# Rotary attention: values by 32x32 blocks of probabilities, and the division on the outputs

### Which function is being tuned?

```python
h = h + _L1_attn_ref(_layernorm(h, axis=-1), L1_attn_qkv_w, L1_attn_qkv_b, L1_attn_proj_w, L1_attn_proj_b)
...
    qkv = (x @ qkv_w.T + qkv_b).reshape(B, S, 3, NUM_HEADS, HEAD_DIM)
    q, k, v = (qkv[:, :, 0], qkv[:, :, 1], qkv[:, :, 2])
    q = _rope(q).transpose(0, 2, 1, 3)
    k = _rope(k).transpose(0, 2, 1, 3)
    v = v.transpose(0, 2, 1, 3)
    scores = jnp.einsum('bhqd,bhkd->bhqk', q, k) / math.sqrt(HEAD_DIM)
    weights = jax.nn.softmax(scores, axis=-1)
    context = jnp.einsum('bhqk,bhkd->bhqd', weights, v)
    context = context.transpose(0, 2, 1, 3).reshape(B, S, H)
    return context @ proj_w.T + proj_b
```

### What does the change do?

The unnormalised probabilities are turned by one VectorE transpose of 128x384, which turns each 32x32 block in its place. The value matmul takes each block as its stationary operand, 48 of them a tile (4 sequences x 12 heads), and gives outputs by tokens, with the sum of the probabilities as a 17th column, from a column of ones in V. VectorE inverts the sums and multiplies the outputs, TensorE turns them with two transposes, and the projection takes two chunks of 96 with the bias in a 97th row. GpSimd's division goes, and so does VectorE's sum. `QK` has two buffers instead of one, and the lags and the order of the stages on each engine are new.

```diff
--- before.py
+++ after.py
         sb = lambda name, shape: mem.enter_context(nc.sbuf_tensor(f"a1_{name}", shape, F32))
         XN, XT = sb("xn", [P, 2, D]), sb("xt", [C + 1, 2, NC, P])
         by_cos, by_sin = sb("by_cos", [P, 2, 2 * D]), sb("by_sin", [P, 2, 2 * D])
-        QK, QKT = sb("qk", [P, 2 * HEADS, HP]), sb("qk_t", [P, 2, 2 * HEADS, HP])
-        PB = sb("probs_blocks", [P, 2, HEADS, P])
-        V, SC = sb("v", [P, 5, HEADS, HP]), sb("scores", [P, 3, HEADS, 32])
-        top, total = sb("top", [P, HEADS]), sb("total", [P, 2, HEADS])
-        OT = sb("o_t", [P, 2, 3, P])
+        QK, QKT = sb("qk", [P, 2, 2 * HEADS, HP]), sb("qk_t", [P, 2, 2 * HEADS, HP])
+        VW = 17
+        V, SC, PT = sb("v", [P, 5, HEADS, VW]), sb("scores", [P, 3, HEADS, 32]), sb("probs_t", [P, 2, HEADS, 32])
+        top, total = sb("top", [P, HEADS]), sb("total", [P, HEADS])
+        O, OT = sb("o", [P, 2, HEADS, 16]), sb("o_t", [C + 1, 2, NC, P])
...
-        inverse_ready, divided = k.count("a_inverse_ready"), k.count("a_divided")
         probs_ready, pv_in = k.count("a_probs_ready"), k.count("a_pv_in")
+        o_ready, o_turned = k.count("a_o_ready"), k.count("a_o_turned")
...
-                pool.memset(QK[:, :, :], 0.0)
-                pool.memset(V[:, :, 1:HEADS, 16:HP], 0.0)
-                pool.memset(V[:, :, 0, 17:HP], 0.0)
-
-                pool.memset(V[:, :, 0, 16:17], 1.0).then_inc(zeros_ready.sem, 1)
+                pool.memset(QK[:, :, :, :], 0.0)
+                pool.memset(V[:, :, :, 16:VW], 1.0).then_inc(zeros_ready.sem, 1)
 
...
                 def rotate(t):
                     pool.wait_ge(turned_in.sem, turned_in.after(t + 1))
-                    if t >= 1:
-
-                        pool.wait_ge(qkt_ready.sem, qkt_ready.after(t))
-                    pool.tensor_tensor(QK[:, :, 0:16], heads(by_cos[:, t % 2, :]), heads(by_sin[:, t % 2, :]), ALU.add).then_inc(rotated.sem, 1)
-
-                def divide(t):
-                    pool.wait_ge(inverse_ready.sem, inverse_ready.after(t + 1))
-                    s = SC[:, t % 3, :, :]
-                    pool.tensor_tensor(s, s, total[:, t % 2, :].unsqueeze(2).broadcast_to([P, HEADS, 32]), ALU.mult).then_inc(divided.sem, 1)
-
-                in_stages(k, (2, add_rows), (0, lambda t: take(t) if t >= 4 else None), (11, divide), (6, normalise), (8, rotate),
-                          (18, lambda t: then.normalise(pool, t)))
+                    if t >= 2:
+
+                        pool.wait_ge(qkt_ready.sem, qkt_ready.after(t - 1))
+                    pool.tensor_tensor(QK[:, t % 2, :, 0:16], heads(by_cos[:, t % 2, :]), heads(by_sin[:, t % 2, :]), ALU.add).then_inc(rotated.sem, 1)
+
+                in_stages(k, (2, add_rows), (0, lambda t: take(t) if t >= 4 else None), (6, normalise), (9, rotate),
+                          (19, lambda t: then.normalise(pool, t)))
 
...
                         pe.wait_ge(ot_ready.sem, ot_ready.after(t))
                     for h in range(HEADS):
-                        g, j = h // 4, h % 4
-                        last = pe.matmul(ps[32 * j:32 * j + 32, 4, g * P:(g + 1) * P], V[:, t % 5, h, :], PB[:, t % 2, h, :], start=True, stop=True)
+                        for b in range(B):
+                            rows = slice(32 * b, 32 * b + 32)
+                            last = pe.matmul(ps[rows, 4, VW * h:VW * (h + 1)], PT[rows, t % 2, h, :], V[rows, t % 5, h, :], start=True, stop=True)
                     last.then_inc(pv_in.sem, 1)
+
+                def turn_out(t):
+                    pe.wait_ge(o_ready.sem, o_ready.after(t + 1))
+                    for c in range(NC):
+                        last = pe.transpose(ps[0:C, 4, (2 + c) * P:(3 + c) * P], O[:, t % 2, 6 * c:6 * c + 6, :].rearrange("p h d -> p (h d)"), k.ident[:, :])
+                    last.then_inc(o_turned.sem, 1)
 
                 def project(t):
                     pe.wait_ge(ot_ready.sem, ot_ready.after(t + 1))
                     if t >= 1:
                         pe.wait_ge(added.sem, added.after(t))
-                    for g in range(3):
-                        last = pe.matmul(ps[:, 6, 0:D], OT[:, t % 2, g, :], w["wo"][:, g, :], start=(g == 0), stop=(g == 2))
+                    for c in range(NC):
+                        r = C + 1 - c
+                        last = pe.matmul(ps[:, 6, 0:D], OT[0:r, t % 2, c, :], w["wo"][0:r, c, :], start=(c == 0), stop=(c == NC - 1))
                     last.then_inc(out_in.sem, 1)
 
...
-                in_stages(k, (10, scores), (7, turn), (19, lambda t: then.turn(pe, t)), (8, qkv), (13, project),
-                          (20, lambda t: then.values(pe, t)), (12, values))
+                in_stages(k, (11, scores), (13, values), (14, project), (7, turn), (20, lambda t: then.turn(pe, t)),
+                          (21, lambda t: then.values(pe, t)), (13, turn_out), (8, qkv))
 
             @block.scalar
             def _(act):
                     act.copy(XT[0:C, t % 2, :, :], ps[0:C, 0, 0:NC * P]).then_inc(xt_ready.sem, 1)
 
                 def spread_out(t):
-                    act.wait_ge(pv_in.sem, pv_in.after(t + 1))
+                    act.wait_ge(o_turned.sem, o_turned.after(t + 1))
                     if t >= 2:
                         act.wait_ge(out_in.sem, out_in.after(t - 1))
-                    act.copy(OT[:, t % 2, :, :], ps[:, 4, 0:3 * P]).then_inc(ot_ready.sem, 1)
+                    act.copy(OT[0:C, t % 2, :, :], ps[0:C, 4, 2 * P:4 * P]).then_inc(ot_ready.sem, 1)
 
 
...
-                in_stages(k, (7, spread_x), (19, lambda t: then.spread(act, t)), (8, values), (10, exps),
-                          (20, lambda t: then.keep(act, t)), (12, spread_out), (2, by_fours(lambda g: norm.root(act, g))),
-                          (13, by_fours(lambda g: then.norm.root(act, g))))
+                in_stages(k, (3, by_fours(lambda g: norm.root(act, g))), (15, by_fours(lambda g: then.norm.root(act, g))), (9, values), (7, spread_x),
+                          (20, lambda t: then.spread(act, t)), (21, lambda t: then.keep(act, t)), (11, exps), (13, spread_out))
 
             @block.vector
             def _(dve):
                 dve.memset(XT[C:C + 1, :, :, :], 1.0)
-                dve.memset(PB[:, :, :, :], 0.0).then_inc(fixed_ready.sem, 1)
+                dve.memset(OT[C:C + 1, :, :, :], 1.0).then_inc(fixed_ready.sem, 1)
                 dve.wait_ge(fixed_ready.sem, fixed_ready.after(1))
...
-                def sums(t):
+                def turn_probs(t):
                     dve.wait_ge(exped.sem, exped.after(t + 1))
                     if t >= 2:
-                        dve.wait_ge(divided.sem, divided.after(t - 1))
-                    k.dve(dve, dve.tensor_reduce(total[:, t % 2, :], SC[:, t % 3, :, :], AX.X, ALU.add))
-                    dve.reciprocal(total[:, t % 2, :], total[:, t % 2, :]).then_inc(inverse_ready.sem, 1)
-
-                def turn_probs(t):
-                    dve.wait_ge(divided.sem, divided.after(t + 1))
+                        dve.wait_ge(pv_in.sem, pv_in.after(t - 1))
+                    dve.transpose(PT[:, t % 2, :, :].rearrange("p h m -> p (h m)"), SC[:, t % 3, :, :].rearrange("p h m -> p (h m)")).then_inc(probs_ready.sem, 1)
+
+                def normalise_out(t):
+                    dve.wait_ge(pv_in.sem, pv_in.after(t + 1))
                     if t >= 2:
-                        dve.wait_ge(pv_in.sem, pv_in.after(t - 1))
-                    for b in range(B):
-                        rows = slice(32 * b, 32 * b + 32)
-                        last = dve.transpose(PB[rows, t % 2, :, rows], SC[rows, t % 3, :, :])
-                    last.then_inc(probs_ready.sem, 1)
+                        dve.wait_ge(o_turned.sem, o_turned.after(t - 1))
+                    o = ps[:, 4, 0:HEADS * VW].rearrange("p (h v) -> p h v", v=VW)
+                    k.dve(dve, dve.reciprocal(total[:, :], o[:, :, 16]))
+                    dve.tensor_tensor(O[:, t % 2, :, :], o[:, :, 0:16], total[:, :].unsqueeze(2).broadcast_to([P, HEADS, 16]), ALU.mult).then_inc(o_ready.sem, 1)
 
...
-                    dve.transpose(QKT[:, t % 2, :, :].rearrange("p h d -> p (h d)"), QK[:, :, :].rearrange("p h d -> p (h d)")).then_inc(qkt_ready.sem, 1)
+                    dve.transpose(QKT[:, t % 2, :, :].rearrange("p h d -> p (h d)"), QK[:, t % 2, :, :].rearrange("p h d -> p (h d)")).then_inc(qkt_ready.sem, 1)
 
...
-                in_stages(k, (11, sums), (12, turn_probs), (3, by_fours(lambda g: norm.invert(dve, g))),
-                          (14, by_fours(lambda g: then.norm.invert(dve, g))), (9, turn_qk), (10, shift), (8, rotate), (13, add), (2, note_rows),
-                          (21, by_fours(lambda g: then.scores(dve, g))))
+                in_stages(k, (9, rotate), (12, turn_probs), (13, normalise_out), (11, shift), (3, by_fours(lambda g: norm.invert(dve, g))),
```

(6 more changed lines are left out.)

### Where does the old version spend its time?

One profiled execution on the slowest core, in us unless ns is written; L12 is line 12 of the kernel. 1 busy time (PEld: TensorE's weight loads), 2 busy tenths in 40 slices (PEclk: granted clock), 3 DMA queues, 4 the chain that ended last, 5 costly groups with the idle time before them and its releaser, 6 DMA issues. The chain is left out here.

```text
span 1309.2 us, 20063 instructions; the slowest of 8 cores (1289.7 to 1309.2 us)
## 1 busy us (share of the span) xinstructions
PE 904.1 (69%) x7468; PEld 747.4 (57%) x7468; DVE 817.6 (62%) x2138; ACT 413.4 (32%) x935; POOL 274.1 (21%) x287
## 2 busy tenths in 40 slices
PE   3167675472399926887788789997878888970028
PEld 1034444372399924666566479996856777950027
DVE  1663799865044325999579749983747973128973
ACT  1143675411122201333322155442316433221012
POOL 0011444422300045543200104430220220000000
PEclk9665886685599966989799699995869895985558
DMA  7206000014300074000000000000000007000000
GB/s 191 66 8 172 1 2 1 1 27 176 110 22 22 20 187 119 13 2 3 1 1 2 1 1 2 2 1 1 1 1 1 1 1 228 1 2 0 0 0 7
DMA packets 23063, 45.63 MB, mean 35 GB/s; under 512 B 7506, under 2 KB 18759, under 8 KB 22167
## 3 DMA queue, kind: packets, MB, share of 16 engines
q1 hardware_dynamic: 21432, 41.21, 11.3%
q0 software_dynamic: 1536, 3.15, 0.8%
HBM read 37.27 MB, written 7.08 MB: 34 GB/s over the span
## 5 line engine op out<-in xcount | busy, mean ns | idle before, releaser
L1992 DVE STREAM_TRANSPOSE a_probs_blocks<-a_scores 32x384 f32<-32x384 f32 x128 | 72.9, 569 | 9.0 <-POOL a_scores L1872 7.5
L635 PE MATMUL psum<-f_xt_slot,f_slot_w 97*128 97x128 f32 (+1 forms) x552 | 68.1, 281 | 0.0
L635 PEld LDWEIGHTS psum<-f_xt_slot,f_slot_w 97*128 97x128 f32 (+1 forms) x552 | 66.1, 197 | 0.5 <-ACT f_xt_slot L666 0.5
L802 PE MATMUL psum<-a_probs_t,a_values 128*32 128x128 f32 x48 | 3.0, 421 | 83.3 <-DVE a_probs_t L786 83.3
L1889 PE MATMUL psum<-a_w,a_xt 97*128 97x384 f32 (+3 forms) x128 | 48.4, 541 | 8.1 <-DVE a_probs_blocks L2026 8.0
L701 DVE TENSOR_TENSOR f_y<-psum,f0b_w 128x192 f32<-128x192 f32 x23 | 8.2, 358 | 67.8 <-PE psum L647 67.8
L802 PEld LDWEIGHTS psum<-a_probs_t,a_values 128*32 128x32 f32 x48 | 2.1, 165 | 84.0 <-issue 84.0
L647 PE MATMUL psum<-f_slot_w,f_hidden 128*128 128x192 f32 x276 | 48.5, 326 | 0.0
L881 DVE BATCH_NORM_STATS2 bn_stats<-residual 128x6 f32<-128x192 f32 x100 | 35.9, 360 | 17.4 <-POOL residual L1174 14.4
L1900 PE MATMUL psum<-identity,a_qn 128*128 128x128 f32 x96 | 18.9, 349 | 39.4 <-POOL a_qn L1862 39.4
L1889 PEld LDWEIGHTS psum<-a_w,a_xt 96*128 96x128 f32 (+1 forms) x128 | 29.8, 253 | 25.9 <-issue 21.3
(11 more groups left out here) (504 smaller groups left out, 2645.0 us busy)
## 6 DMA issues: line engine op xcount, KB each, us to landing
f0a_w<-in_f0a_w SPq DMA_DIRECT2D x1, 5376.0 KB, 24.9
f0b_w<-in_f0b_w SPq DMA_DIRECT2D x1, 5376.0 KB, 18.5
tok_x<-in_tok_x SPq DMA_DIRECT2D x4, 896.0 KB, 12.8
f_w<-in_f_w SPq DMA_DIRECT2D x1, 3584.0 KB
f2late_w<-in_f2late_w SPq DMA_DIRECT2D x1, 3072.0 KB, 11.3
routed_x<-zeros SPq DMA_DIRECT2D x1, 2208.0 KB, 8.4
routed_y<-f_y SPq DMA_DIRECT2D x23, 96.0 KB, 1.6
f_x_sorted<-routed_x SPq DMA_DIRECT2D x2, 768.0 KB, 8.2
```

What stands on the lines that cost most here:

```text
L635: last = pe.matmul(ps[:, 2 + 2 * (s % 2) + f // HALF, f % HALF * P:(f % HALF + 1) * P], w1s[0:r, s % RING, c, f * P:(f + 1) * P], XT[0:r, ...
L1992: last = dve.transpose(PT[out_rows, t % 2, :, rows], SC[rows, t % 3, :, 32 * c:32 * c + 32])
```

### How fast was the old version?

| | before |
|---|---|
| time, median of 3 runs (lowest to highest) | 1317.38 us (1315.42 to 1343.63) |
| profiled execution: its own time | 1311.3 us |
| profiled execution: span of the slowest core | 1309.2 us |
| spans of all cores | 1289.7 to 1309.2 us |
| PE busy | 904.1 us (69%) |
| DVE busy | 817.6 us (62%) |
| ACT busy | 413.4 us (32%) |
| POOL busy | 274.1 us (21%) |

### Did it help?

New time over old: 1.0108, so slower.

The changed kernel takes 1323.64 us (median of 17 runs; 17 runs of the kernel before, beside them: 1310.40 us). The ratio is 1.0108, 95% interval 1.0081 to 1.0135: slower by about 14 us, where 13 us less were forecast. The ratio leaves out the executions of either kernel in which the cores of one die were granted a lower clock and took some per cent longer. The profiled execution took 1327.23 us, its slowest core's span is 1325.3 us (before: 1311.3 and 1309.2).

A forecast was written before the change was run, and what follows sets the result against it. VectorE sets the pace, with TensorE close behind bounding some nine rounds after the change. Gains of 8 + 13 = 21 us, less about 3 for depth and 5 for lower clock, leave 13 us: 1304 us, range 1293 to 1317.

The forecast's parts named there:

- VectorE's relief: Rotary attention tiles: VectorE saves 0.55 for the sum and 1.67 on transposes, pays 0.35 for the multiplication: 1.9 us a tile.
- 30 had been forecast: VectorE's saving of 1.9 us a tile, taken over 16 tiles: 30 us, not all of which reach the end.
- The floor of 6.1 us for TensorE's round: Some nine rounds beside the next layer's tiles: TensorE's 6.0 us at full clock plus about 0.1 us bounds each round.
- 21 had been forecast: Gain before charges: 8 us from some nine TensorE-bound rounds plus 13 us from seven where VectorE stays the limit.
- a charge of 5 us for the clock: Rounds at the lower clock, which are TensorE's, were taken to cost 5 us of the gain.
- 0.9 us a round: Gain claimed for each of some nine rounds with the next layer's tiles alongside, where TensorE limits.
- The step that failed: TensorE's value stage: 24 value matmuls become 96 passes shaped like the scores', taking 1.02 us.
- TensorE gains about 0.1 us: TensorE's work per round grows about 0.1 us: value swap, two transposes at about 0.42 us, a third of projection's 1.14 saved.
- One more step in the pipeline's depth: At the pipeline's ends, one further step was claimed to cost about 3 us.
- The opposite case: Small value passes and lower clock make TensorE's rounds 8.7 us, not 7.1; 16 tiles lose 26 us: 1343 us; slower chance 0.05.

### Why was the prediction wrong?

The layer is the stretch from GpSimd's first gather to the first matmul of the next block; its ramp ends at the first transpose of q and k, its middle at the last addition to the residual, and the rest is its drain. Its times are means over the eight cores of one profiled execution each. A pass is one matmul instruction in the trace; each value matmul of the kernel is two.

The forecast was 13 us faster; measured were 14 us slower. The main cause of the loss: the 96 small value passes a tile. With the change left as it is and only the value matmuls put back into 24 passes of 128 columns (a copy for timing, whose values mix heads and sequences), the layer takes 156.2 us instead of 191.4 (before the change 177.0), and the kernel 0.983 of the time before instead of 1.011. The 35 us that this one stage costs swallow the 21 us that the change would gain without it, and 14 us more.

- **VectorE's relief, forecast as 1.9 us a tile, was right.** The single transpose of the probabilities took 568 ns (forecast 556), the multiplication on the outputs 357 ns (forecast 345), and over the whole program VectorE was busy for 33 us less (817.6 to 784.7), where 30 had been forecast.
- **The floor of 6.1 us for TensorE's round held, but not with these values.** The prediction let a round fall no further than that while the next layer's tiles run alongside. With the values in their old shape the first three such rounds, from scores to scores, took 5.96, 5.96 and 5.74 us on every core; in the changed kernel they took 6.0 to 6.8, 8.3 to 11.5 and 7.3 to 9.7 us. The middle of the layer fell from 129.7 to 102.0 us with the old shape: 28 us, where 21 had been forecast before a charge of 5 us for the clock. In the changed kernel it took 132.2 us. (In the forecast 7.1 less 6.1 is 1.0 and not 0.9 us a round, which moves its sum by 1 us.)
- **The step that failed: the change "swaps 24 value matmuls for 96 passes shaped like the scores', which take 1.02 us", so that "TensorE gains about 0.1 us" a round.** The duration was right (0.98 us where nothing stopped them), but it is not the price of 72 more passes, each with its weight load. TensorE stood idle with neither an engine nor a semaphore to release it for 16.4 us of the layer, 0.4 before; 66 of 67 such stops of over 1 us ended 1.1 to 1.6 us after a 16 KB instruction transfer had ended, which is read as instructions that arrive too late. And its granted clock fell from the upper to the lower of its two levels (2.4 and 1.2 GHz) for 69.3 us of middle and drain, 34.5 before, 12.3 with the values in their old shape. The 5 us that the prediction charged for the lower clock were too small a term: the 34.8 us more at that level are worth up to 17 us, by an estimate that takes half of them. Of the stops of over 1 us, 65 began at full clock, and 43 of these had a fall of the clock during them or within 2 us of their end; in middle and drain the clock fell 59 times in all on the eight cores.
- **How the 35 us add up.** The stops differ by 16.4 - 4.9 = 11.5 us between the changed kernel and the one with the old shape; the time at half clock by 69.3 - 12.3 = 57 us, worth at most half of that, 28.5 us, if TensorE is the limit throughout. That is an estimate of at most 40 us for 35 measured. How much of the clock's part the stops bring about, and how much the small passes by themselves, stays open: no run kept the small passes and took the stops away. A stop doesn't always bring a fall: with the old shape none of 15 did, and with the small passes added to the kernel before 18 of 33. And the clock fell without stops, too, with 12 value matmuls a tile and 128x128 probabilities as the stationary operand (92.7 us at half clock, 0.9 us of stops).
- **Why the small passes weren't harmless.** Put on top of the kernel before, 72 more of them a tile brought 10.3 us of stops, no more time at half clock (26.1 us, 34.5 without them) and no measurable loss (ratio 1.0007, 0.9974 to 1.0040); VectorE, busy 98.80 of 106 us, still set the pace there. The change took that cover away. The prediction saw TensorE close behind VectorE and charged 5 us for the lower clock; it didn't ask what TensorE's own stream would do once it led.
- **One more step in the pipeline's depth, priced at 3 us, cost more.** The ramp grew by 7.0 us, and by 8.0 us with the new order alone, whose layer is 6.5 us longer (ratio 1.0053, 1.0000 to 1.0106). The step falls where gathered rows land late: the rotation now waits behind one tile more, and GpSimd's last two waits for such rows ahead of it were 9.33 and 4.21 us on the slowest core. The new values in the old order had no longer ramp (30.5 us against 31.9) and were still slow (1.0104, 1.0030 to 1.0177).
- **The opposite case named the right mechanism and the wrong size.** The prediction's strongest way to the other side had many small passes and a lower clock stretch the rounds from 7.1 to 8.7 us, with 1343 us and a chance of 0.05 for slower by over 2%. From the first to the last addition to the residual a round took 6.9 us (6.5 before, 5.2 with the old shape): the mechanism came, and it took back all that was won and not 26 us on top of the old time. Slower by over 2% it wasn't (ratio 1.0108); but the range, up to 1317 us, left no room for a small loss.

### What carries over to other kernels?

When an engine is relieved, price the next one not only by the durations of its new instructions but by its whole stream: how many instructions a round must be supplied, and which clock it was granted in the rounds in which it led. Here an operation cut into many small matmuls was next to free while another engine set the pace, and dear as soon as TensorE did; the cheap test is to put back the shape of that one operation, with every wait kept, in a copy for timing. And a step more in a pipeline's depth is priced in the stretch where it falls: in this ramp behind late transfers it cost 7 to 8 us.

### What did the hardware show that was not expected?

- TensorE can outrun its instructions in straight-line code: in the changed kernel it stopped for up to 2.4 us inside runs of 32x32 passes. Instruction transfers of 16 KB were 27 in 160 us instead of 18, and 66 of 67 stops of over 1 us ended 1.1 to 1.6 us after the end of one. So did all 15 with the old shape and all 33 with the small passes added to the kernel before.
- A pass isn't priced by its moving columns alone. 24 passes with 32 stationary and 128 moving columns took 0.86 us where successive matmuls write to four different groups of 32 output partitions, and 2.81 us where all write to the same 32 (and to the same columns of them; no run tells the two apart). 24 passes with 128 stationary and 17 moving columns took 3.6 us a tile, and weight loads ran for 37.9 of their 39.3 us. The Trainium skill ("TensorEngine Tiling (Array Packing)", Key Properties) says that different tiles of the array can load weights and multiply in parallel; the 0.86 us against 2.81 us agree.
- With those 128 stationary columns the granted clock was 0.67 over 106 us in which TensorE was busy for 105.76: a closed-up TensorE isn't yet one at full clock.
